# Projection stage: sums of later values from high and low parts in one-pass matmuls, in place of two-pass fp32 matmuls

### What is the reference?

```python
def _L0_attn_b_ref(x, Wq, Wk, Wv, Wo):
    ...
    q = (x @ Wq).reshape(B, T, H, Dh)
    k = (x @ Wk).reshape(B, T, H, Dh)
    v = (x @ Wv).reshape(B, T, H, Dh)
    scores = jnp.einsum('bthd,bshd->bhts', q, k)
    mask = jnp.tril(jnp.ones((T, T), dtype=scores.dtype))
    scores = scores * mask
    attn = jax.nn.softmax(scores / T ** 0.5, axis=-1)
    out = jnp.einsum('bhts,bshd->bthd', attn, v).reshape(B, T, H * Dh)
    return out @ Wo
...
    x = x + _L0_attn_b_ref(_layernorm(x, axis=-1), L0_attn_b_Wq, L0_attn_b_Wk, L0_attn_b_Wv, L0_attn_b_Wo)
```

### Which lines change?

The values and `rest` get high and low parts, and mask and ones get copies in f32r. The sums of a tile are then four matmuls in f32r, in place of two in fp32. ScalarE now copies the values and writes the high parts of values and `rest`; VectorE writes the low parts of the values, in place of the copy; GpSimd writes the low parts of `rest` after its four additions, and TensorE waits for these.

```diff
--- before.py
+++ after.py
@@ -1149,15 +1149,19 @@
         identity = sbuf("identity", [P, P])
         after = sbuf("after", [P, P])
         ones = sbuf("ones", [P, P])
+        after_mask = sbuf("after_mask", [P, P], f32r)
+        all_ones = sbuf("all_ones", [P, P], f32r)
 
         follows = sbuf("follows", [P, CHUNKS])
         norm = Norm(nc, ctx, "p")
         xT = Split(sbuf, "xT", [P, KT, CHUNK])
         queries, keys = (Split(sbuf, n, [P, KT, CHUNK]) for n in ("queries", "keys"))
         values = sbuf("values", [P, TT, D])
+        value_parts = Split(sbuf, "value_parts", [P, TT, D])
 
 
         rest = sbuf("rest", [P, TT + 1, D])
+        rest_parts = Split(sbuf, "rest_parts", [P, TT, D])
         sums = sbuf("sums", [P, TT, D])
         weights = Weights(sem, [
             (split, w[n].rearrange("(k p) n -> p k n", p=P), to[:])
@@ -1169,6 +1173,7 @@
         sums_filled, sums_drained, rest_ready = sem("sums_filled"), sem("sums_drained"), sem("rest_ready")
         queries_stored, keys_stored = sem("queries_stored"), sem("keys_stored")
         values_stored, sums_stored = sem("values_stored"), sem("sums_stored")
+        value_high, rest_high, rest_low = sem("value_high"), sem("rest_high"), sem("rest_low")
 
 
         Q0, V0, K0, X0, TILES, BEFORE = 0, 4, 8, 12, 16, 4
@@ -1240,6 +1245,7 @@
 
                 wait_for(pool, sums_filled, TT * i)
                 wait_for(pool, rest_ready, RESTS * i)
+                wait_for(pool, rest_low, TT * i)
                 pool.tensor_tensor(
                     rest[:, 0, :], rest[:, TT, :], follows[:, bass.ds(i, 1)].broadcast_to([P, D]), ALU.mult
                 ).then_inc(rest_ready, 1)
@@ -1248,6 +1254,11 @@
 
                     pool.wait_ge(rest_ready, RESTS * i + n + 1)
                     pool.tensor_tensor(rest[:, n + 1, :], rest[:, n, :], values[:, t, :], ALU.add).then_inc(rest_ready, 1)
+                for n in range(TT):
+                    pool.wait_ge(rest_high, TT * i + n + 1)
+                    pool.tensor_tensor(
+                        rest_parts.low[:, n, :], rest[:, n, :], rest_parts.high[:, n, :].bitcast(fp32), ALU.subtract
+                    ).then_inc(rest_low, 1)
                 if norms_more(i):
 
                     pool.wait_ge(bank_filled, tiles_before(i) + X0 + KT)
@@ -1266,7 +1277,7 @@
             pe.wait_ge(constants_loaded, 16 * 3)
             pe.wait_ge(norm.xn_ready, 1)
             turn_x()
-            pe.wait_ge(ones_set, 2)
+            pe.wait_ge(ones_set, 4)
 
             def step(i, last):
                 start = tiles_before(i)
@@ -1311,10 +1322,12 @@
 
                 pe.wait_ge(bank_drained, start + K0 + KT)
                 for n, t in enumerate(from_last):
-                    pe.wait_ge(rest_ready, RESTS * i + n + 1)
+                    pe.wait_ge(rest_low, TT * i + n + 1)
                     out = banks[:, SUM_BANK + n, :]
-                    pe.matmul(out, after[:], values[:, t, :], start=True, stop=False)
-                    pe.matmul(out, ones[:], rest[:, n, :], start=False, stop=True).then_inc(sums_filled, 1)
+                    pe.matmul(out, after_mask[:], value_parts.high[:, t, :], start=True, stop=False)
+                    pe.matmul(out, after_mask[:], value_parts.low[:, t, :], start=False, stop=False)
+                    pe.matmul(out, all_ones[:], rest_parts.high[:, n, :], start=False, stop=False)
+                    pe.matmul(out, all_ones[:], rest_parts.low[:, n, :], start=False, stop=True).then_inc(sums_filled, 1)
 
             all_steps(pe, step)
 
@@ -1326,6 +1339,10 @@
                     act.activation(split.high[:, k, :], banks[:, bank + k, :], ACT.Copy).then_inc(high_ready, 1)
 
             highs(0, xT, X_BANK)
+            act.wait_ge(constants_loaded, 16 * 3)
+            act.wait_ge(ones_set, 2)
+            act.activation(after_mask[:], after[:], ACT.Copy).then_inc(ones_set, 1)
+            act.activation(all_ones[:], ones[:], ACT.Copy).then_inc(ones_set, 1)
             for n in range(3):
                 weights.write_high(act, n)
 
@@ -1334,6 +1351,16 @@
 
                 wait_for(act, queries_stored, 16 * STORES * i)
                 highs(start + Q0, queries, Q_BANK)
+                wait_for(act, values_stored, 16 * i)
+                wait_for(act, sums_filled, TT * i)
+                wait_for(act, rest_ready, RESTS * i)
+                for n, t in enumerate(from_last):
+                    act.wait_ge(bank_filled, start + V0 + n + 1)
+                    act.activation(values[:, t, :], banks[:, V_BANK + n, :], ACT.Copy)
+                    act.activation(value_parts.high[:, t, :], banks[:, V_BANK + n, :], ACT.Copy).then_inc(value_high, 1)
+                for n in range(TT):
+                    act.wait_ge(rest_ready, RESTS * i + n + 1)
+                    act.activation(rest_parts.high[:, n, :], rest[:, n, :], ACT.Copy).then_inc(rest_high, 1)
                 wait_for(act, keys_stored, 16 * STORES * i)
                 highs(start + K0, keys, K_BANK)
                 if not last:
@@ -1365,12 +1392,12 @@
                 start, high = tiles_before(i), KT + HIGHS * i
                 lows(high, queries, Q_BANK)
 
-                wait_for(dve, values_stored, 16 * i)
                 wait_for(dve, sums_filled, TT * i)
-                wait_for(dve, rest_ready, RESTS * i)
                 for n, t in enumerate(from_last):
-                    dve.wait_ge(bank_filled, start + V0 + n + 1)
-                    dve.tensor_copy(values[:, t, :], banks[:, V_BANK + n, :]).then_inc(bank_drained, 1)
+                    dve.wait_ge(value_high, TT * i + n + 1)
+                    dve.tensor_tensor(
+                        value_parts.low[:, t, :], banks[:, V_BANK + n, :], value_parts.high[:, t, :].bitcast(fp32), ALU.subtract
+                    ).then_inc(bank_drained, 1)
                 if norms_more(i):
                     norm.take_moments(dve, i + 2)
                 lows(high + KT, keys, K_BANK)
```

### What did one profiled run look like?

The page is one execution under the profiler, slowest core; times in us unless marked ns, Lnnn a source line. Parts: engine busy times, 40 slices in busy tenths (PEclk is TensorE's granted clock), DMA queues, the critical chain, the costliest instruction groups (busy, mean ns, idle before and its releaser), DMA issues. The chain is left out here.

```text
span 2849.6 us, 42259 instructions
## 1 busy us (share of the span) xinstructions
PE 2570.5 (90%) x15264; PEld 1537.8 (54%) x15264; DVE 1505.8 (53%) x1898; ACT 1090.0 (38%) x2523; POOL 610.5 (21%) x452
## 2 busy tenths in 40 slices
PE   6999998699789999299999989999899999796999
PEld 5777776487667776133333333333333333375777
DVE  4555555567343322656565656665565653134764
ACT  3444544112022121055555545555455555311111
POOL 1334332123033331110202111111102021001321
PEclk9999999799989999589999989999899999898999
DMA  4111110333344444723423232323324120263242
GB/s 117 45 45 44 64 53 30 105 118 103 107 160 177 177 154 158 178 56 70 91 60 90 72 72 64 86 75 65 78 69 92 42 64 9 93 234 129 96 132 74
DMA packets 180904, 267.05 MB, mean 94 GB/s; under 512 B 11409, under 2 KB 67473, under 8 KB 180753
## 3 DMA queue, kind: packets, MB, share of 16 engines
q1 hardware_dynamic: 178576, 256.62, 30.6%
q0 software_dynamic: 2176, 8.39, 0.9%
HBM read 172.43 MB, written 92.27 MB: 93 GB/s over the span
## 5 line engine op out<-in xcount | busy, mean ns | idle before, releaser
L1989 ACT ACTIVATE exps_b<-banks_b 128x512 f32<-128x512 f32 (+3 forms) x1280 | 616.8, 532 | 448.3 <-PE banks_b L1871 427.5
L2027 DVE TENSOR_REDUCE piece_peaks_b<-banks_b 128x4 f32<-128x2048 f32 x192 | 440.3, 2293 | 333.0 <-PE banks_b L1835 332.5
L1871 PE MATMUL banks_b<-queries_b,keys_b 97*128 97x512 f32 (+3 forms) x1280 | 507.6, 452 | 48.0 <-ACT exps_b L1989 21.5
L1871 PEld LDWEIGHTS banks_b<-queries_b,keys_b 97*128 97x128 f32 x1280 | 219.8, 193 | 419.7 <-ACT exps_b L1989 221.8
L1778 POOL TENSOR_TENSOR exps_b<-exps_b,since_b 128x512 f32<-128x512 f32 x128 | 163.8, 1280 | 1098.0 <-ACT exps_b L1989 1098.0
L1890 PE MATMUL banks_b<-exps_b,values_b 128*32 128x512 f32 (+3 forms) x2560 | 311.5, 560 | 0.3 <-POOL exps_b L1778 0.2
L1901 PE MATMUL banks_b<-exps_b,ones_b 128*32 128x512 f32 (+3 forms) x2560 | 304.1, 548 | 0.0
L1835 PE MATMUL banks_b<-keys_high_b,queries_high_b 32*128 32x512 f32 (+3 forms) x1664 | 159.3, 424 | 76.0 <-DVE piece_peaks_b L2027 31.2
L1835 PEld LDWEIGHTS banks_b<-keys_high_b,queries_high_b 32*128 32x128 f32 x1664 | 74.6, 196 | 172.8 <-issue 87.8
L1901 PEld LDWEIGHTS banks_b<-exps_b,ones_b 128*32 128x32 f32 x2560 | 80.3, 114 | 145.9 <-issue 139.1
L1006 ACT ACTIVATE xT_high_e<-banks_e 128x512 fp32r<-128x512 f32 x64 | 34.4, 602 | 283.5 <-PE banks_e L202 283.4
(11 more groups left out here) (259 smaller groups left out, 4491.9 us busy)
## 6 DMA issues: line engine op xcount, KB each, us to landing
queries_b<-qT SPq DMA_DIRECT2D x96, 256.0 KB, 5.8
keys_b<-kT SPq DMA_DIRECT2D x96, 256.0 KB, 5.5
x_e<-x SPq DMA_DIRECT2D x16, 1024.0 KB, 6.0
result_e<-x SPq DMA_DIRECT2D x16, 1024.0 KB, 5.5
x_a<-x SPq DMA_DIRECT2D x8, 1024.0 KB, 7.9
result_a<-x SPq DMA_DIRECT2D x8, 1024.0 KB, 5.7
x<-result_a SPq DMA_DIRECT2D x8, 1024.0 KB, 4.3
x<-result_e SPq DMA_DIRECT2D x8, 1024.0 KB, 7.4
```

Source lines behind the costliest of these rows:

```text
L1871: pe.matmul(out[:, 0 : CHUNK - q0], keys[0 : ROWS + 1, j // TT, h, tile(j % TT)], queries[0 : ROWS + 1, c, h, q0:], start=True, stop=True, ...
L1989: act.activation(exps[u % KEPT][:, h, 0:width], bank[:, 0:width], ACT.Exp, scale=B_SCALE).then_inc(bank_drained, 1)
L2027: dve.tensor_reduce(piece_peaks[:, :, a, 3 + k], four, AX.X, ALU.max).then_inc(entry_taken, 1)
```

### How long did it take before?

| what | before |
|---|---|
| time, median of 3 runs (lowest to highest) | 2854.07 us (2850.44 to 2854.55) |
| time of the profiled execution itself | 2851.27 us |
| its span in the trace | 2849.6 us |
| mean granted TensorE clock over the span | 0.947 |
| TensorE busy, matmuls | 2570.5 us, 90% |
| VectorE busy | 1505.8 us, 53% |
| ScalarE busy | 1090.0 us, 38% |
| GpSimd busy | 610.5 us, 21% |

### Faster or slower?

The edit saved 0.9% of the run time.

The changed kernel takes 2826.96 us (median of 4 runs, 2824.97 to 2830.93) against 2853.14 us (median of 4, 2850.44 to 2854.55): a ratio of 0.991 with a 95% interval of 0.9896 to 0.9924, a gain of 26 us (22 to 30).

What follows compares the result with a forecast made beforehand. The prediction took TensorE to bound the stage: 3.15 us less a chunk, 25 us over 8 chunks, with about 1 us given back, led to 2830 us, range 2825 to 2836.

Steps and rivals of the forecast that it cites:

- TensorE bounds the stage: Projection stage: TensorE busy all 42.00 of 42 us a chunk, so whatever it no longer issues shortens the chunk.
- The sums go from 6.88 to 3.7 us: TensorE's sums in each chunk: 16 one-pass instructions at 0.23 us, removing 3.15 us a chunk, 25 us over 8.
- ScalarE takes about 7 us more a chunk and GpSimd 5.4: Added work per chunk: ScalarE twelve passes of about 0.57 us, GpSimd four subtractions of about 1.35; all far below 39.
- Each low part of `rest` is there before TensorE wants it: GpSimd's chain: first low part near 1000.3, before sums start at 1004.16; last about 1004.3, wanted at about 1007.
- If GpSimd's subtractions took 3.6 us each: Strongest case for slower: last low part near 1013.3, chunks ending about 2.7 us later, 2876 us; slower had chance 0.02.
- About 1 us is given back: Loss of about 1 us: two mask copies at the start, and ScalarE draining sums closer to the next queries.

### Why was the prediction right?

The main cause of the gain is TensorE's time in the sums of later values: in each of the stage's eight chunks of 512 tokens their sixteen matmul instructions took 6.88 us in fp32 and take 3.7 us in f32r, and TensorE has no idle time there but 1.4 us in the last chunk, before and after. A chunk went from 42.20 to 39.09 us, 25 us over eight. The run that isolates it: with all the added work of the other engines in place and only the fp32 matmuls put back, a chunk took 42.21 us again and the kernel 2850.53 us against 2853.51. Each half of the matmuls changed alone (mask times values, ones times `rest`) gave 1.6 us a chunk. One matmul in fp32 cost TensorE 0.86 us, in two instructions, and one in f32r 0.233, in one instruction, so even four of the latter in place of two of the former are a gain. The Trainium skill (FP8 and Floating Point Precision, section TensorE Precision Notes) says that true FP32 takes four passes through the array; the trace agrees roughly in cost, at 0.86 / 0.233 = 3.7, and shows them as two instructions.

- *TensorE bounds the stage, so each microsecond that it no longer issues counts.* It was busy for 42.00 of 42 us of a chunk before, and for 39.24 of 39.24 after, both at a granted clock of 1.00.
- *The sums go from 6.88 to 3.7 us, 3.15 a chunk, 25 in all.* A chunk became 3.11 us shorter; eight times that is 24.9.
- *ScalarE takes about 7 us more a chunk and GpSimd 5.4, both far below 39.* ScalarE went from 9.15 to 15.71 us and GpSimd from 15.39 to 20.55.
- *Each low part of `rest` is there before TensorE wants it, the first by 3.9 us, the last by some 2.7.* `rest`'s additions began 10.8 us before the sums where it was 11.9, so 1.1 us later, for an expected 1.2. The first low part ended about 4.1 us before the sums began, and the last 3.2 us before the matmuls of the last tile; four subtractions took 5.04 us and not 5.4. When GpSimd computed each low part twice, a chunk took 41.00 us: beyond some 3 us of slack the chain does reach TensorE.
- *If GpSimd's subtractions took 3.6 us each, a chunk would end 2.7 us later than before the change, 2876 us in all.* They took 1.26 us each (5.04 / 4), so this case did not arise. Its price was too low by its own numbers: TensorE waits for a low part ahead of all four matmuls of a tile, so 0.93 us would follow after the last low part (at 1013.3 by that forecast), and the sums would end at 1014.2, 3.2 us later than the 1011.04 of the kernel before; that makes about 2880 us.
- *About 1 us is given back, by the mask copies and by later read-outs.* About that much was given back (25.2 us less 24.1, the gain from the stage's first product to the next stage's first transfer), but not there. The mask copies cost next to nothing: from the stage's first transfer to its first product it was 23.08 us (774.63 to 797.71) and became 23.14 (775.91 to 799.05). The later read-outs held up a weight load by 0.2 us in six chunks, of which only about 0.02 us a time reached the matmuls. Most of it was not foreseen: at the end of the stage it takes 0.8 us longer from the last store until the next stage loads. So the size of this term came out right by luck.
- *2830 us, 2825 to 2836.* Measured were 2826.96 us and, run again beside the two halves, 2830.43 us. From the stage's first product to the next stage's first transfer the traces show 24.1 us less (345.53 to 321.44); the 26.2 us between the medians holds differences of other stages too, and its interval, 22 to 30 us, contains 24.1.

### What carries over to other kernels?

Where TensorE is never idle, count its instructions and the distance between their starts, and only then ask whether the other engines can feed the cheaper form in time; here about 90 us of added ScalarE and GpSimd work made no chunk longer (42.21 us with all of it and the fp32 matmuls, against 42.20), because it lay in idle time and its last result came 3 us before TensorE wanted it. Find that slack by the time between the last operand and its first reader, since it is what a slower engine or a longer chain would use up. When a change is worth 10 us in 2850, read it from the period of the changed stage in the trace: that repeated within 0.02 us here, while whole times wandered by 10.

### What did the runs show of the hardware?

The attention stage, with the same instructions in every kernel, took 1310.8 to 1322.2 us in eight traces. TensorE's clock dips there in single stretches: in a 50 us stretch that starts 1000 us after the stage's first load, the granted clock, as a mean over the stretch, was 0.93 in the kernel before and 1.00 in the kernel with all the added work and the fp32 matmuls put back. What sets off a dip in one execution and not in another is not shown by these runs. In the projection stage the clock stood at 1.00 in all eight traces from 835 to 1100 us, and its period repeated within 0.02 us between traces of the same kernel.
